# The last two feed-forward blocks of an attention kernel: a new place for one, finer pieces and filler products for the other

## What was changed

In the table, block 6's second half moves from 18 to 29.5 steps after the start of block 7's attention to 13.5 to 16.5, so ahead of that attention's last exponentials. For all layer-1 blocks the rounding of the first product's input and its transposes now stand ahead of the diagonal of the scales and its product. Block 7's SiLU goes by chunk of 128 channels, its transposes follow each chunk into both banks, maximum and rounding read those banks, VectorE does one of the two evictions of `hq_t`, and `down`, the output and its store go by tile of 128 tokens. `fill` makes products into `sm0`, which nobody reads any more, between the steps of the tail.

```diff
             add(max(e + 17, free), "read_q", k1, 0)
         else:
             add(e + 7, "max_x", k, 0)
-            add(e + 7, "back_x", k, 0)
-            add(e + 7.5, "round_x", k, 0)
-            add(e + 8, "spread_scale", k, 0)
-            add(e + 8.5, "xq_t", k, 0)
+            add(e + 7, "round_x", k, 0)
+            add(e + 7.5, "back_x", k, 0)
+            add(e + 8, "xq_t", k, 0)
+            add(e + 8.5, "spread_scale", k, 0)
             add(e + 9.5, "up", k, 0)
             add(e + 10, "tap", k, 0)
             add(e + 10, "up", k, 1)
...
             add(e + 11, "conv", k, 1)
             add(e + 11.5, "conv", k, 2)
             add(e + 12, "conv", k, 3)
-            add(e + 12, "silu", k, 0)
-            add(e + 13, "silu", k, 1)
+            if k == NB - 1:
+                for c in range(CH):
+                    add(e + 13 + c / 2, "silu", k, c)
+            else:
+                add(e + 12, "silu", k, 0)
+                add(e + 13, "silu", k, 1)
 
             late = k == NB - 2
-            add(e + (18 if late else 14), "hid_t", k, 0)
-            add(e + (18.5 if late else 14.5), "hid_t", k, 1)
-            add(e + (18.5 if late else 14.5), "max_h", k, 0)
-            add(e + (19 if late else 15), "max_h", k, 1)
-            f = e + (21.5 if late else 15.5)
+            h = e + (15 if k == NB - 1 else 13.5 if late else 14)
+            add(h, "hid_t", k, 0)
+            add(h + 0.5, "hid_t", k, 1)
+            add(h + 0.5, "max_h", k, 0)
+            add(h + 1, "max_h", k, 1)
+            f = h + (1 if late else 1.5)
             add(f, "scale_h", k, 0)
             add(f, "round_h", k, 0)
             add(f + 0.5, "round_h", k, 1)
-            add(f + 1, "hq_t", k, 0)
-            add(f + 1.5, "hq_t", k, 1)
-            last = e + (29.5 if late else 18)
+            add(f + (0.5 if late else 1), "hq_t", k, 0)
+            add(f + (1 if late else 1.5), "hq_t", k, 1)
+            last = f + (2 if late else 2.5)
             add(last, "down", k, 0)
             add(last + 0.5, "store", k, 0)
+            if k == NB - 1:
+                add(last + 0.5, "down", k, 1)
+                add(last + 1, "store", k, 1)
     for u in range(UNITS):
         add(KT * (u + 1) - LEAD / 2, "split_max", u, 0)
         add(KT * (u + 1) - LEAD / 2 + 2.5, "max_t", u, 0)
...
                                      max_rows[k % 2][:, :]).then_inc(max_placed[k % 2], 16)
                     elif kind == "store":
                         _, b = BLOCKS[k]
-                        wait_emptied(sp, ("down", k, 0))
-                        sp.dma_start(out[b].rearrange("(t p) d -> p t d", p=128), y_out[:, :, :]).then_inc(stored, 16)
-            sp.wait_ge(stored, 16 * B)
+                        wait_emptied(sp, ("down", k, t))
+                        if k == NB - 1:
+                            sp.dma_start(out[b, 128 * t:128 * t + 128, :], y_out[:, t, :]).then_inc(stored, 16)
+                        else:
+                            sp.dma_start(out[b].rearrange("(t p) d -> p t d", p=128), y_out[:, :, :]).then_inc(stored, 16)
+            sp.wait_ge(stored, 16 * (B + 1))
 
         @block.gpsimd
         def _(pool):
...
                     if task in JOB:
                         bank = JOB[task] % 2
                         side, side16 = sides[bank], sides16[bank]
+                    if k == NB - 1 and (kind == "hid_t" or kind == "hq_t" and t == 0):
+                        continue
                     if kind in ("proj_k", "x_t", "proj_q", "proj_v", "heads_t", "xq_t", "spread_scale", "hid_t", "hq_t", "max_t"):
                         act.wait_ge(filled, JOB[task] + 1)
                     if kind == "proj_k":
...
                             act.wait_ge(filled, JOB[[q for q in JOB if q[0] == "hq_t"][QT * n - 1]] + 1)
                         else:
                             act.wait_ge(round_set, 2)
-                        nc.scalar.activation(h_tmp[:, t, :], h_tmp[:, t, :], ACT.Identity, bias=round_bias[:, 0:1],
-                                             scale=h_scale[:, t:t + 1]).then_inc(h_added, 1)
-                        act.wait_ge(h_added, n + 1)
+                        if k == NB - 1:
+                            nc.scalar.activation(h_tmp[:, t, :], sides[JOB[("hid_t", k, t)] % 2][:, :], ACT.Identity, bias=round_bias[:, 0:1],
+                                                 scale=h_scale[:, t:t + 1]).then_inc(emptied[JOB[("hid_t", k, t)] % 2], 1)
+                            wait_emptied(act, ("hid_t", k, t))
+                        else:
+                            nc.scalar.activation(h_tmp[:, t, :], h_tmp[:, t, :], ACT.Identity, bias=round_bias[:, 0:1],
+                                                 scale=h_scale[:, t:t + 1]).then_inc(h_added, 1)
+                            act.wait_ge(h_added, n + 1)
                         nc.scalar.activation(h_q[:, t, :], h_tmp[:, t, :], ACT.Identity, bias=round_bias[:, 1:2]).then_inc(h_quant[1], 1)
                     elif kind == "tap":
                         wait_emptied(act, ("up", k, t))
...
                             nc.scalar.activation(y[:, c, :], hid[:, c, 1:S + 1], ACT.Identity, bias=conv_sb[:, c, 3:4],
                                                  scale=conv_sb[:, c, 1:2]).then_inc(tapped, 1)
                     elif kind == "silu":
-                        act.wait_ge(conved, 2 * NTH[task] + 2)
-                        nc.scalar.activation(tanh_y[:, 2 * t:2 * t + 2, :], y[:, 2 * t:2 * t + 2, :], ACT.Tanh, scale=0.5).then_inc(tanhed, 1)
+                        if k == NB - 1:
+                            act.wait_ge(conved, NTH[("conv", k, t)] + 1)
+                            nc.scalar.activation(tanh_y[:, t, :], y[:, t, :], ACT.Tanh, scale=0.5).then_inc(tanhed, 1)
+                        else:
+                            act.wait_ge(conved, 2 * NTH[task] + 2)
+                            nc.scalar.activation(tanh_y[:, 2 * t:2 * t + 2, :], y[:, 2 * t:2 * t + 2, :], ACT.Tanh, scale=0.5).then_inc(tanhed, 1)
                     elif kind == "hid_t":
                         if NTH[task] >= QT:
                             act.wait_ge(h_quant[t], NTH[task] // QT)
...
                                                             ALU.mult, ALU.add))
                         nc.vector.scalar_tensor_tensor(y[:, t, :], hid[:, t, 2:S + 2], conv_sb[:, t, 2:3], y[:, t, :],
                                                        ALU.mult, ALU.add).then_inc(conved, 1)
+                    elif kind == "silu" and k == NB - 1:
+                        dve.wait_ge(tanhed, NTH[task] + 1)
+                        nc.vector.scalar_tensor_tensor(y[:, t, :], tanh_y[:, t, :], 1.0, y[:, t, :], ALU.add, ALU.mult).then_inc(silued, 1)
                     elif kind == "silu":
                         dve.wait_ge(tanhed, NTH[task] + 1)
                         flat = [a[:, 2 * t:2 * t + 2, :].rearrange("p c s -> p (c s)") for a in (tanh_y, y)]
                         nc.vector.scalar_tensor_tensor(flat[1], flat[0], 1.0, flat[1], ALU.add, ALU.mult).then_inc(silued, 1)
                     elif kind == "max_h":
-                        wait_emptied(dve, ("hid_t", k, t))
-                        ins = nc.vector.tensor_reduce(h_max[:, t:t + 1], h_tmp[:, t, :], X, ALU.max, apply_absolute_value=True)
+                        if k == NB - 1:
+                            dve.wait_ge(filled, JOB[("hid_t", k, t)] + 1)
+                            h_src = sides[JOB[("hid_t", k, t)] % 2][:, :]
+                        else:
+                            wait_emptied(dve, ("hid_t", k, t))
+                            h_src = h_tmp[:, t, :]
+                        ins = nc.vector.tensor_reduce(h_max[:, t:t + 1], h_src, X, ALU.max, apply_absolute_value=True)
                         if t == 1:
                             link(ins)
                     elif kind == "scale_h":
...
                     elif kind == "round_h" and t == 0:
                         if NTH[task] >= QT:
                             dve.wait_ge(filled, JOB[[q for q in JOB if q[0] == "hq_t"][NTH[task] - QT]] + 1)
-                        link(nc.vector.tensor_scalar(h_tmp[:, t, :], h_tmp[:, t, :], h_scale[:, t:t + 1], ROUND, ALU.mult, ALU.add))
+                        if k == NB - 1:
+                            nc.vector.tensor_scalar(h_tmp[:, t, :], sides[JOB[("hid_t", k, t)] % 2][:, :], h_scale[:, t:t + 1], ROUND,
+                                                    ALU.mult, ALU.add).then_inc(emptied[JOB[("hid_t", k, t)] % 2], 1)
+                            wait_emptied(dve, ("hid_t", k, t))
+                        else:
+                            link(nc.vector.tensor_scalar(h_tmp[:, t, :], h_tmp[:, t, :], h_scale[:, t:t + 1], ROUND, ALU.mult, ALU.add))
                         nc.vector.tensor_scalar(h_q[:, t, :], h_tmp[:, t, :], ROUND, None, ALU.subtract).then_inc(h_quant[0], 1)
+                    elif kind == "hq_t" and k == NB - 1 and t == 0:
```

(54 more changed lines are left out.)

## The computation

```python
# layer 0
x = x + xattn0(query=layernorm(x), keys=ctx, values=ctx)      # softmax(q k' / sqrt(128)) v, Wo, bo
x = x + L0_ffn(layernorm(x))                                  # kernel: second layernorm, gamma, beta
# layer 1
x = x + xattn1(query=layernorm(x), keys=ctx, values=ctx, mask) # scale 1/sqrt(8)
h = bit_linear(layernorm(x), w1)       # 128 -> 512; activations rounded to 8 bits per token, weights to -1, 0, 1
h = silu(depthwise_conv1d(h, conv_w) + conv_b)                # 3 taps along the tokens, per channel
x = x + bit_linear(h, w2)              # 512 -> 128; each token's 512 values share one scale
```

## Baseline

| | |
|---|---|
| time, median of 3 (lowest to highest) | 343.26 us (342.19 to 345.0) |
| profiled execution, time and span | 344.57 us, span 342.8 us |
| busy in the span: PE, DVE, ACT, POOL | 277.7, 256.3, 210.0, 102.5 us |
| TensorE's granted clock, mean of the span | 0.943 |
| last exponential ends | 312.25 us |
| last `pv` copied out (`o_raw`), start | 313.00 us |
| block 7's `hid` in SBUF from | 325.17 us |
| last `y_out` starts | 339.89 us |

### Its profile

How to read it: one execution, slowest core, us unless ns; L and a number is a source line. 1 busy time by engine, 2 the same in 40 slices (tenths; PEclk the granted TensorE clock), 3 DMA queues, 4 the chain that set the end, 5 groups by cost and what they waited for, 6 DMA issues and landing times.

```text
span 342.8 us, 14761 instructions
## 1 busy us (share of the span) xinstructions
PE 277.7 (81%) x6274; PEld 170.7 (50%) x6274; DVE 256.3 (75%) x683; ACT 210.0 (61%) x457; POOL 102.5 (30%) x220
## 2 busy tenths in 40 slices
PE   3228899888988899999997878999999887987432
PEld 1103555555655455756664435666666445644221
DVE  4229887997877996787788797777689987563683
ACT  3013377757775777576766767666665756796353
POOL 6828735004440773055305000163301000100100
PEclk9759899999999999999999999999999999999755
DMA  4625976400442094225122500024110000000000
GB/s 134 153 92 149 197 235 188 95 4 2 136 89 62 6 232 97 52 71 121 49 54 94 95 2 2 21 97 94 50 50 5 2 3 16 7 2 3 2 15 17
DMA packets 20375, 23.98 MB, mean 70 GB/s; under 512 B 2358, under 2 KB 17622, under 8 KB 19542
## 3 DMA queue, kind: packets, MB, share of 16 engines
q1 hardware_dynamic: 19484, 22.31, 24.6%
q10 hardware_dynamic: 826, 0.72, 0.7%
HBM read 13.44 MB, written 9.37 MB: 67 GB/s over the span
## 4 chain that ended last, share of the span: by engine, by line
PE 54%; DVE 16%; ACT 11%; issue 9%; DMA 6%; ACTq 1%; POOL 1%; SPq 0%; DVEq 0%; POOLq 0%
PE st L872 19%; PE sm L872 11%; PE pv L926 10%; PE side L872 10%; ACT probs L578 5%; DVE row_max L703 4%; DMA qst<-q_scratch 3%; DVE masked L706 3%; DMA q_scratch<-q_parts 2%; PE side L1015 1%; DVE y L834 1%; ACT k_f L609 1%; ACTq L354 1%; ACT y L669 1%; DMA ctx_sb<-ctxT 1%
## 5 line engine op out<-in xcount | busy, mean ns | idle before, releaser
L578 ACT ACTIVATE probs<-st 128x512 f32<-128x512 f32 x256 | 138.4, 591 | 6.2 <-PE st L872 5.7
L872 PE MATMUL sm<-kst,qst 128*32 128x512 bf16 x1024 | 105.3, 389 | 21.9 <-DMA qst<-q_scratch 14.0
L872 PE MATMUL st<-qst,kst 128*32 128x256 bf16 x2048 | 105.7, 275 | 7.8 <-ACT probs L578 5.5
L703 DVE TENSOR_REDUCE row_max<-sm 128x1 f32<-128x512 f32 x128 | 83.6, 685 | 30.3 <-PE sm L872 28.8
L706 DVE CUSTOM_DVE_ANT_0 masked<-sm,mask_max 128x512 bf16<-128x512 f32 x128 | 85.9, 686 | 26.1 <-PE sm L872 24.8
L872 PEld LDWEIGHTS st<-qst,kst 128*32 128x32 bf16 x2048 | 57.7, 97 | 52.2 <-ACT probs L578 15.0
L926 PE MATMUL pv<-probs,vst 128*32 128x256 f32 x1024 | 79.5, 381 | 0.4 <-ACT probs L578 0.3
L872 PE MATMUL st<-mask_exp,id 128*32 128x512 bf16 x512 | 52.0, 381 | 6.2 <-ACT probs L578 5.8
L872 PEld LDWEIGHTS sm<-kst,qst 128*32 128x32 bf16 x1024 | 30.4, 97 | 35.0 <-DMA qst<-q_scratch 14.6
L545 POOL CAST max_parts<-row_max 128x8 bf16<-128x8 f32 x32 | 7.0, 218 | 108.8 <-DVE row_max L706 82.3
L926 PEld LDWEIGHTS pv<-probs,vst 128*32 128x32 f32 x1024 | 31.2, 109 | 10.9 <-ACT probs L578 1.6
(11 more groups left out here) (121 smaller groups left out, 336.5 us busy)
## 6 DMA issues: line engine op xcount, KB each, us to landing
kst<-k_scratch SPq DMA_DIRECT2D x14, 384.0 KB, 5.5
k_scratch<-k_parts SPq DMA_DIRECT2D x7, 384.0 KB, 2.6
qst<-q_scratch SPq DMA_DIRECT2D x14, 192.0 KB, 5.3
k_scratch<-k_parts SPq DMA_DIRECT2D x7, 256.0 KB, 2.9
q_scratch<-q_parts SPq DMA_DIRECT2D x7, 192.0 KB
k_scratch<-k_parts SPq DMA_DIRECT2D x10, 128.0 KB, 2.8
q_scratch<-q_parts SPq DMA_DIRECT2D x7, 128.0 KB
ctx_sb<-ctxT SPq DMA_DIRECT2D x2, 256.0 KB, 3.0
```

What stands on the lines that cost most here:

```text
L578: nc.scalar.activation(probs[step % NP][:, 2 * odd:2 * odd + 2, :], st[half % NST][:, :, :], ACT.Exp, scale=SCALES[layer]).then_inc(exp_do ...
L703: nc.vector.tensor_reduce(m_out, sm[count % 2][:, :], X, ALU.max).then_inc(max_taken, 1)
L872: ins = nc.tensor.matmul(out[c:c + 32], lhsT[:, c:c + 32], rhs, start=start, stop=stop)
```

## A guess before measuring

ScalarE paces the last attention, then one dependent chain with no engine full. A loss of 4.4 us against gains of 4.4 us plus perhaps 0.5 us gave 342.7 us, between 340.3 and 344.9 us 8 times in 10.

## Measured

New time over old: 1.0122, so slower.

| | before | changed |
|---|---|---|
| median, us (lowest to highest) | 342.87 (342.19 to 345.0), 4 runs | 347.3 (346.9 to 348.22), 4 runs |
| ratio to before | | 1.0122, 95% interval 1.0073 to 1.0172 |
| profiled execution: time, span | 344.57, 342.8 | 348.22, 346.4 |
| mean granted clock | 0.943 | 0.985 |

The change made the kernel slower, by 4.4 us at the medians. A second measurement (experiment 6) gave 1.0078. TensorE's clock was higher on average and the time longer all the same. Over half of that rise in the mean clock isn't the filler's: it lies in the first 40 us, far from the edited tail (0.84 and 0.76 in the two halves before, 1.00 and 1.00 after).

What follows compares the result with a forecast made beforehand.

Steps and rivals of the forecast that it cites:

- 4.9 us of gains in the tail: Behind the attention: 4.4 us from the 2.0, 0.9, 0.7 and 0.8 us gains, plus perhaps 0.5 us from shorter queues.
- The attention ends about 4.4 us later: End of block 7's attention: block 6's moved half adds 3.8 us of ScalarE work and about 0.6 us of waiting.
- That ScalarE's work sets this stretch: While the last attention runs, ScalarE sets the pace, busy 5.00 of 5 us between 305 and 310 us.
- the way to 345.5 us: Slower case: the clock falls despite the filler and the moved chain waits for every hand-over on ScalarE, giving 345.5 us.
- It only held back the heads' transpose, by some 0.8 us, which comes back: In the tail, block 6's work at its old place delayed the heads' transpose; moving it regains some 0.8 us.
- The scale 2.0 us earlier: Last block until the scale: early rounding, chunk-wise transposes and no PSUM copy, less slower SiLU products, gain 2.0 us in all.
- Chunk-wise transposes leave two of eight behind the last SiLU: Last block: only two of eight transposes remain after the last SiLU, where 1.94 us stood.
- 0.9 us behind the rounding: Last block after the rounding: the down product by query tile and evictions on two engines give about 0.9 us.
- 0.7 us by the clock: Tail: filler holds TensorE's clock at 1.00, where it was 0.50 from 325 to 330 us, shortening remaining products by 0.7 us.
- 0.5 us perhaps from shorter queues: On top of the 4.4 us of gains, perhaps 0.5 us more from shorter queues.

Runs made afterwards that it cites:

- experiment 6: The changed kernel measured once more with no edit: 346.06 us, ratio 1.0078 to the kernel before.

## Afterwards

### Why the prediction was wrong

The forecast was almost no change, 342.7 us (340.3 to 344.9). The measured times are 347.3 us (ratio 1.0122) and, once more, 346.06 us (ratio 1.0078).

**The main cause is the place of block 6's second half.** Moved ahead of the end of block 7's attention, it puts its whole chain (transposes, copy, maximum, scale, rounding, transposes) in front of the last exponential and the last value product. That move alone, on the kernel before, took it to a ratio of 1.0155 (348.51 us). Taking it back in the changed kernel without the filler between the convolutions brought 344.59 us down to 340.5 us, a ratio of 0.9905. In the traces, the stretch from block 6's SiLU to the copy of the last value product went from 3.39 to 7.91 us with the move alone, and was 3.40 us in the changed kernel with the move taken back.

**The step that failed is the balance.** The prediction had this cost nearly right, 4.4 us, and set 4.9 us of gains in the tail against it. Of these 4.9 us, 2.72 us came (27.50 us from that copy to the end of the output before, 24.78 us after). The largest miss is from the first product in SBUF to block 7's last scale, where 1.3 us was due and 0.36 us came: filler instructions, counted only as a gain of clock, stood in front of the transposes and cost 0.9 to 1.2 us there.

**Point by point:**

- *"The attention ends about 4.4 us later."* Near in size, in part by luck. It was 4.52 us with the move alone and 4.97 us in the changed kernel. The prediction took it as 3.8 us of ScalarE work plus 0.6 us of waiting. With the move alone ScalarE stood idle for 1.36 us instead (1.05 us for block 6's transposes, 0.31 us for the scale), and one eviction of 0.6 us ran behind the last exponential. Two misses nearly cancel.
- *That ScalarE's work sets this stretch.* Only half the mechanism. With 2.7 us of that work handed to VectorE the stretch was 8.28 us, against 7.92 us without this edit, while ScalarE was idle for 3.57 us at its end. Of the 8.28 us at most some 0.9 us is a fallen clock, an estimate from two value products of 1.10 us each instead of 0.62 and 0.64 us. The value products also stand behind block 6's transposes in TensorE's queue, and TensorE waited 2.01 us for the rounded values. With the move alone the last exponential came 0.5 us later than these transposes; without ScalarE's part, TensorE's order holds the end back about as long. The Trainium skill, "Perfetto Trace Analysis", section "Identifying the Most-Contended Engine", advises to find the engine with the highest occupancy and work on that one first; in this stretch the advice would have named ScalarE, and relieving it did not shorten the stretch. The Trainium skill, "TensorE: Matmul & The Clock Gate", section "The mechanism" under "Part 3: Packing small matmuls", says that matmuls start and end strictly in program order; the trace with ScalarE relieved agrees, since the ready value product ran only after the transposes (313.37, then 313.59 us).
- *The clock at the end of the attention.* Not in the sum; the prediction named a falling clock only as the way to 345.5 us. In the changed kernel TensorE did nothing for 2.0 us, waiting for that chain, and the granted clock then fell to 0.50 (0.55 from 316 to 317 us). The last value products then took 1.08 us instead of 0.64. This is the step from 7.92 to 8.36 us; the same code kept 1.00 there in one of the other traces.
- *"It only held back the heads' transpose, by some 0.8 us, which comes back."* This was block 6's hindrance to block 7's next step at its old place, and the gain failed to appear. With the move alone the time from the copy of the last value product to the norm was 7.22 us instead of 7.33 us, and with the whole change it was 6.80 to 7.16 us. Block 6's product and output now stand between that copy and block 7's next step, so one hindrance took the place of the other. With the move alone the clock also fell there, and the output projection took 1.08 us instead of 0.65.
- *The scale 2.0 us earlier.* Its own terms (0.7, three quarters of 1.94, and 0.60, less 0.3) add up to about 2.5 us, not 2.0. Rounding ahead of the diagonal gave 0.3 us with no filler and 0.7 us with the clock held (4.84, 4.58, 4.14 us from the norm to the first product in SBUF), where 0.7 us was put on the order alone. From there to the scale the changed kernel gained 0.36 us (10.32 to 9.96), and 1.29 us without the filler between the convolutions, which is the 1.3 us of the prediction. The prediction had said of the filler only that it holds the clock. In fact, between the convolutions the clock was 0.50 all the same, and 44 unread matmul instructions took 4.88 us in front of the transposes.
- *"Chunk-wise transposes leave two of eight behind the last SiLU."* Wrong, though the stretch without that filler came out at the size forecast. VectorE does the four SiLU products in a row behind all convolutions, 1.43 us in all, and eight transposes at the low clock take 1.94 us. Two of eight would be about 0.5 us, by that row; the transposes ended 1.04 us behind the last SiLU product at best, in the kernel with the move taken back, and 1.91 us behind it in the changed kernel.
- *0.9 us behind the rounding (`down` by tile, evictions on two engines), and 0.7 us by the clock.* Right together, not apart. The scale to the end of the output took 5.01 us before, 4.40 us with no filler, and 3.87 us with it, so the order gave 0.6 us there and the clock 0.5 us. With the 0.4 us from the norm to the first product, the clock gave about 1.0 us.
- *"0.5 us perhaps from shorter queues."* Nothing answers to it.

So the two sides, put down as 4.4 us lost and 4.9 us gained, were 4.97 us and 2.72 us in the profiled pair, a loss of 2.25 us at the output. The last write added 1.0 us there, for a reason that no run shows; 0.3 us had already gone before the changed stretch, which is inside what traces of the same code differ by there. The pair differs by 3.6 us in span, the medians by 4.4 us; no trace shows where the rest lies.

### What to carry to other kernels

Work that is moved "into the shadow" of another stage must not put its dependent chain in front of that stage's last instruction on an in-order queue. Count the chain's latency up to that instruction, and look at each queue's order, not only at which engine is full. Work that waits for three engines in turn is cheap where the other chain also waits: here, in the tail that it was taken out of, its place was worth 4.1 us at the medians.

Filler products are part of the queue. By the traces they gave about 1.0 us where the next useful product was surely later, and cost 0.9 to 1.2 us where it was due. At the low clock each of them took 0.63 us instead of 0.38 us, so they stand in the way longer just where the clock has already fallen.

### What the runs showed of the hardware that was not expected

The granted clock fell within a stretch that was well used on both sides of a gap of 2.0 us. These windows of the changed kernel, one microsecond each, show TensorE busy 1.00, 1.00, 0.53, 0.00, 0.46 and 0.95 us, and the clock at 0.55 in the last:

```profile
311.00:312.00 1.00, 1.00 (x17) 0.51 (x16) 0.00 (x0) 0.58 (x2) 0.00 (x0) 1.00 0.00 0
312.00:313.00 1.00, 1.00 (x16) 0.65 (x20) 0.69 (x1) 0.95 (x3) 0.00 (x0) 1.00 0.00 0
313.00:314.00 1.00, 0.53 (x16) 0.14 (x8) 0.78 (x2) 1.00 (x3) 0.00 (x0) 1.00 0.00 0
314.00:315.00 1.00, 0.00 (x0) 0.00 (x0) 0.89 (x5) 0.69 (x2) 0.00 (x0) 1.00 0.00 0
315.00:316.00 1.00, 0.46 (x23) 0.39 (x24) 0.39 (x1) 0.97 (x3) 0.00 (x0) 1.00 0.00 0
316.00:317.00 1.00, 0.95 (x24) 0.55 (x16) 0.00 (x0) 1.00 (x4) 0.00 (x0) 0.55 0.00 0
```

It isn't the same in each execution: the kernel without the filler between the convolutions has the same code up to there and showed 1.00 from 315 to 320 us. Six traces have this 2.0 us wait of TensorE; the clock fell to 0.50 right behind it in four of them, and stayed at 1.00 in two, that one and the move alone.
